# Row sums as a column of the value products in a three-stage decoder layer

## The diff under test

The value products are turned round: probabilities are the stationary operand, and the context, widened by a column of ones and one of zeros, the moving one (258 columns). So tokens lie on partitions, and column 256 holds the row sum. ScalarE copies the result to SBUF (`read_values`); TensorE transposes it in a new ring item "V"; ScalarE and VectorE halve the transposed values; the output products follow. GpSimd's additions and TensorE's products with ones go. The output products move from j = 2, 3 to j = 5, 6, and ScalarE reads the first two score groups of the next pair (AHEAD) during the pass over the current one.

```diff
+        pool.memset(keep["cNh"][0][:, :, D:D + 1].bitcast(F32), 1.0).then_inc(pad_set, 1)
+        pool.memset(keep["cNh"][0][:, :, D + 1:D + 2].bitcast(F32), 0.0).then_inc(pad_set, 1)
+        pool.memset(keep["cNl"][0][:, :, D:D + 2].bitcast(F32), 0.0).then_inc(pad_set, 1)
...
-    BANKS, RING = 3, 2
+    BANKS, RING, AHEAD = 3, 2, 2
...
     def before_scores(p, j):
 
         out = []
-        if j in (2, 3) and p >= 2:
-            out.append(("O", 2 * (p - 2) + j - 2, 0))
-        if p % 2 and j in (4, 6):
-            out.append(("X", (p + 1) // 2, (j - 4) // 2))
+        if j == 2 and p >= 2:
+            out.append(("V", p - 2, 0))
+        if p % 2 and j in (3, 4):
+            out.append(("X", (p + 1) // 2, j - 3))
+        if j in (5, 6) and p >= 2:
+            out.append(("O", 2 * (p - 2) + j - 5, 0))
         return out
...
-    values = [pA[:, 0:COLS], pR[:, 0, 0:COLS]]
+    values = [pA[:, 0:D + 2], pR[:, 0, 0:D + 2]]
...
-        def add_up(p, j):
...
-            acc = part[0:rows(j), 0:len(GROUPS[j])]
-            pool.tensor_tensor(acc, acc, new, ALU.add).then_inc(part_ready, 1)
...
-        def values_high(p):
+        def read_values(p):
 
             act.wait_ge(value_mm, NG * (p + 1))
             if p >= 1:
-                act.wait_ge(bank_full, place[("O", 2 * p - 1, 0)] + 1)
-            for ch in range(DC):
-                last = act.activation(vT[0][:, ch], values[ch], ACT.Copy)
-            last.then_inc(value_high, 1)
+                act.wait_ge(bank_full, place[("V", p - 1, 0)] + 1)
+                act.wait_ge(rinv_ready, p)
+            for t in range(2):
+                last = act.activation(vn[:, t], values[t], ACT.Copy)
+            last.then_inc(value_read, 1)
...
                 act.wait_ge(prob_low, NG * (p - 1) + j + 1)
-                act.wait_ge(part_ready, part_at(p - 1, max(j, 1)))
...
         for p in range(PAIRS):
-            if p >= 2:
-                values_high(p - 2)
             early, late = early_pieces(p), late_pieces(p)
             for j in range(NG):
                 for it in before_scores(p, j):
-                    if it[0] == "X":
+                    if it[0] != "O":
                         high(it)
-                read_scores(p, j)
+                if p == 0 or j >= AHEAD:
+                    read_scores(p, j)
...
+                if p >= 1 and j == 4:
+                    read_values(p - 1)
+                if p + 1 < PAIRS and j >= NG - AHEAD:
+                    read_scores(p + 1, j - NG + AHEAD)
...
-        def values_low(p):
...
-            dve.reciprocal(rinv[:, a:a + 2], sums).then_inc(row_dve, 1)
+            dve.reciprocal(rinv[:, a:a + 2], vn[:, :, D]).then_inc(rinv_ready, 1)
...
         for p in range(PAIRS):
-            if p >= 2:
-                values_low(p - 2)
...
-                for ch in range(DC):
-                    l = [c[b % 2][0:r, kt, ch * P:(ch + 1) * P] for c in (cNh, cNl)]
-                    m = [t[0:r, kt] for t in pT]
-                    pe.matmul(values[ch], l[0], m[0], start=(kt == 0), stop=False)
-                    pe.matmul(values[ch], l[0], m[1], start=False, stop=False)
-                    last = pe.matmul(values[ch], l[1], m[0], start=False, stop=(kt == CT - 1))
+                for t in range(2):
+                    l = [m[0:r, kt, t * P:(t + 1) * P] for m in pT]
+                    c = [m[b % 2][0:r, kt] for m in (cNh, cNl)]
+                    pe.matmul(values[t], l[0], c[0], start=(kt == 0), stop=False)
+                    pe.matmul(values[t], l[1], c[0], start=False, stop=False)
+                    last = pe.matmul(values[t], l[0], c[1], start=False, stop=(kt == CT - 1))
...
+            elif kind == "V":
+                pe.wait_ge(value_read, a + 1)
+                to = bank.rearrange("p (c n) -> p c n", n=COLS)
+                for t in range(2):
+                    for ch in range(DC):
+                        last = pe.transpose(to[:, ch, t * P:(t + 1) * P], vn[:, t, ch * P:(ch + 1) * P], ident[:])
             else:
-                pe.wait_ge(value_low, a // 2 + 1)
+                pe.wait_ge(bank_free, place[("V", a // 2, 0)] + 1)
...
-                if j == 4 and p >= 1:
-                    row_sums(p - 1)
```

More of the change, by code:

```diff
@@ L63, in context_pieces @@
         out.append((d["ctx"][b, t * P:(t + 2) * P, :].rearrange("(t p) d -> p t d", p=P),
-                    lambda s: raw[:, s].rearrange("p (t d) -> p t d", d=D), ch[par][:, t:t + 2], cl[par][:, t:t + 2]))
+                    lambda s: raw[:, s].rearrange("p (t d) -> p t d", d=D), ch[par][:, t:t + 2, 0:D], cl[par][:, t:t + 2, 0:D]))
     out.append((d["ctx"][b, (CT - 1) * P:CTX, :], lambda s: raw[0:CLAST, s, 0:D],
-                ch[par][0:CLAST, CT - 1], cl[par][0:CLAST, CT - 1]))
+                ch[par][0:CLAST, CT - 1, 0:D], cl[par][0:CLAST, CT - 1, 0:D]))
     return out
@@ L208, in gpsimd @@
             pool.tensor_tensor(wl[:, m], w[:, m], wh[:, m].bitcast(F32), ALU.subtract).then_inc(wl_pool, 1)
-        for m in (keep["cTh"][0], keep["cTl"][0]):
-            pool.memset(m[:, :, CTX:CPAD].bitcast(F32), 0.0).then_inc(pad_set, 1)
-        pool.wait_ge(pad_set, 2)
+        pool.memset(keep["cNh"][0][:, :, D:D + 1].bitcast(F32), 1.0).then_inc(pad_set, 1)
+        pool.memset(keep["cNh"][0][:, :, D + 1:D + 2].bitcast(F32), 0.0).then_inc(pad_set, 1)
+        pool.memset(keep["cNl"][0][:, :, D:D + 2].bitcast(F32), 0.0).then_inc(pad_set, 1)
+        pool.wait_ge(pad_set, 3)
         pool.wait_ge(ld_bout, 16)
@@ L613, in most_at @@
     def most_at(p):
-        return 3 * p + 1
+        return 2 * p + 1
     def diag_at(p):
-        return 3 * p + 2
-    def rinv_at(p):
-        return 3 * p + 3
+        return 2 * p + 2
     def turn_at(p):
-        return 3 * p + 1
+        return 2 * p + 1
     def shift_at(p):
[L626 to L635, removed]
+        return 2 * p + 2
     def rows(j):
@@ L662, in stage_attention @@
             ring += behind_values(p, j)
-    ring += [("O", TILES - 4, 0), ("O", TILES - 3, 0)]
+    ring += [("V", PAIRS - 2, 0), ("O", TILES - 4, 0), ("O", TILES - 3, 0)]
     for j in range(NG):
         ring += behind_values(PAIRS, j)
-    ring += [("O", TILES - 2, 0), ("O", TILES - 1, 0)]
+    ring += [("V", PAIRS - 1, 0), ("O", TILES - 2, 0), ("O", TILES - 1, 0)]
     place = {it: n for n, it in enumerate(ring)}
@@ L679, in stage_attention @@
     onesr = st.sb("onesr", [P, P], F32R)
-    part = st.sb("part", [P, 2, COLS])
-    total = st.sb("total", [P, COLS])
+    vn = st.sb("vn", [P, 2, D + 2])
     mx = st.sb("mx", [P, 2])
     rinv = st.sb("rinv", [P, TPB])
-    one = st.sb("one", [P, 1])
     stats = st.sb("stats", [P, TILES, 6])
@@ L689, in stage_attention @@
     pS, pA, pR = keep["pQ"], keep["pA"], keep["pR"]
-    values = [pA[:, 0:COLS], pR[:, 0, 0:COLS]]
+    values = [pA[:, 0:D + 2], pR[:, 0, 0:D + 2]]
     turned = pS[:, 3, 0:COLS].rearrange("p (t n) -> p t n", n=P)
     shift = pS[:, 3, COLS:2 * COLS]
-    sums = pS[:, 3, 0:2]
     gru = keep["gru"]
@@ L704, in stage_attention @@
         st.sem(n) for n in ("score_mm", "score_read", "row_dve", "row_mm", "shifted"))
-    raised, prob_high, prob_low, part_ready = (
-        st.sem(n) for n in ("raised", "prob_high", "prob_low", "part_ready"))
-    value_mm, value_high, value_low, x3_ready = (st.sem(n) for n in ("value_mm", "value_high", "value_low", "x3_ready"))
+    raised, prob_high, prob_low = (st.sem(n) for n in ("raised", "prob_high", "prob_low"))
+    value_mm, value_read, rinv_ready, x3_ready = (st.sem(n) for n in ("value_mm", "value_read", "rinv_ready", "x3_ready"))
     filled, ld_key, ld_bq = st.sem("filled"), st.sem("ld_key"), st.sem("ld_bq")
@@ L749, in half @@
             return (xT if a <= BATCH else xT1)[which][:, i], bank
+        if kind == "V":
+            return vT[which][:].rearrange("p c n -> p (c n)"), bank
         return qT[which][:, i], bank
@@ L758, in wait_overwrite @@
             eng.wait_ge(bank_full, place[("Q", a - 1, DC - 1)] + 1)
+        elif kind == "V" and a >= 1:
+            eng.wait_ge(bank_full, place[("O", 2 * a - 1, 0)] + 1)
         elif kind == "Q":
@@ L770, in sync @@
         sp.dma_start(keep["down"][:], d["downT"].rearrange("(k p) n -> p k n", p=P)).then_inc(ld_key, 16)
-        sp.wait_ge(filled, 3)
+        sp.wait_ge(filled, 2)
         for h in range(2):
@@ L782, in gpsimd, with sum_columns @@
         pool.memset(onesr[:].bitcast(F32), 1.0).then_inc(filled, 1)
-        pool.memset(one[:], 1.0).then_inc(filled, 1)
         pool.memset(key[:], 0.0).then_inc(filled, 1)
+        def sum_columns():
+            wait_recurrence(pool)
+            pool.memset(cNh[1][:, :, D:D + 1].bitcast(F32), 1.0).then_inc(filled, 1)
+            pool.memset(cNh[1][:, :, D + 1:D + 2].bitcast(F32), 0.0).then_inc(filled, 1)
+            pool.memset(cNl[1][:, :, D:D + 2].bitcast(F32), 0.0).then_inc(filled, 1)
         def roots(n, a, e):
@@ L801, in piece_low @@
```

(64 more changed lines are left out.)

## What the kernel has to compute

```python
x = x + recurrence(layernorm(x))
def attention(x, context, Wq, Wk, Wv):            # x (4, 512, 256), context (4, 1601, 256)
    q, k, v = x @ Wq.T, context @ Wk.T, context @ Wv.T
    attn = softmax(q @ k.T * 256 ** -0.5, axis=-1)
    return attn @ v
x = x + attention(layernorm(x), ctx, Wq, Wk, Wv)
x = x + product_key_ffn(layernorm(x))
```

## The kernel as it stood

| what | before |
| --- | --- |
| time, median of 3 runs | 465.51 us (465.25 to 466.52) |
| the profiled execution: its own time, span of the trace | 467.56 us, 465.8 us |
| busy TensorE, VectorE, ScalarE, GpSimd | 402.2, 359.4, 266.6, 301.9 us |
| GpSimd's additions of groups (the 48 of all pairs) | 10.4 + 59.6 us |
| VectorE's low halves of probabilities, 56 | 67.6 us, 1224 ns each |
| ScalarE's score reads, exponentials, high halves, 56 of each | 31.2, 33.2, 32.5 us |
| from 173 to 328 us of the span (five pairs): TensorE, VectorE, ScalarE, GpSimd busy; granted clock | 123.07, 113.29, 75.90, 88.05 us; 0.89 |

### Its profile

The page is one execution under the profiler, slowest core; times in us unless marked ns, Lnnn a source line. Parts: engine busy times, 40 slices in busy tenths (PEclk is TensorE's granted clock), DMA queues, the critical chain, the costliest instruction groups (busy, mean ns, idle before and its releaser), DMA issues.

```text
span 465.8 us, 8139 instructions
## 1 busy us (share of the span) xinstructions
PE 402.2 (86%) x2680; PEld 371.4 (80%) x2680; DVE 359.4 (77%) x1117; ACT 266.6 (57%) x567; POOL 301.9 (65%) x265
## 2 busy tenths in 40 slices
PE   6999999994968939979489698594899999999887
PEld 5888888984968929879489697593887899899876
DVE  4787968878796785867947858679359699989997
ACT  3886594545474454563823745336036698777753
POOL 1799998638396494483962955508002775989994
PEclk9999999995999978989869899798799999899999
DMA  7601321011402113022031120000000000000111
GB/s 247 218 2 42 76 68 30 10 62 44 120 23 75 27 45 117 2 55 70 23 93 46 46 78 1 0 1 0 1 1 24 1 1 1 13 24 25 34 36 56
DMA packets 19993, 21.39 MB, mean 46 GB/s; under 512 B 3180, under 2 KB 16624, under 8 KB 19952
## 3 DMA queue, kind: packets, MB, share of 16 engines
q1 hardware_dynamic: 18832, 19.96, 14.7%
q10 hardware_dynamic: 1120, 0.92, 0.6%
HBM read 18.78 MB, written 2.10 MB: 45 GB/s over the span
## 4 chain that ended last, share of the span: by engine, by line
PE 59%; DVE 21%; POOL 10%; issue 6%; ACT 3%; DMA 1%; SPq 0%; DVEq 0%; ACTq 0%; POOLq 0%
PE keep_pQ L75 9%; DVE att_pTl L1024 9%; PE keep_pQ L77 9%; PE keep_pQ L76 9%; POOL ffn_prod L1421 8%; DVE att_prob L1017 3%; PE context_pR L533 2%; PE context_pA L533 2%; PE context_pR L75 2%; POOL ffn_near L1489 2%; PE context_pR L76 2%; PE context_pR L77 2%; PE ffn_pK L1970 1%; PE context_pA L1193 1%; PE context_pA L1194 1%
## 5 line engine op out<-in xcount | busy, mean ns | idle before, releaser
L1024 DVE TENSOR_TENSOR att_pTl<-att_prob,att_pTh 128x512 fp32r<-128x512 f32 (+1 forms) x56 | 67.6, 1224 | 5.3 <-ACT att_pTh L886 5.3
L878 ACT ACTIVATE att_prob<-att_prob 128x512 f32<-128x512 f32 (+1 forms) x56 | 33.2, 597 | 57.1 <-DVE att_prob L1017 56.7
L814 POOL TENSOR_TENSOR att_part<-att_part,att_prob 128x512 f32<-128x512 f32 (+1 forms) x40 | 59.6, 1490 | 5.6 <-ACT att_prob L878 3.3
L871 ACT ACTIVATE att_prob<-keep_pQ 128x512 f32<-128x512 f32 (+1 forms) x56 | 31.2, 564 | 54.8 <-PE keep_pQ L77 54.2
L1421 POOL TENSOR_TENSOR ffn_prod<-ffn_first,ffn_near 128x1024 f32<-128x1024 f32 (+1 forms) x29 | 54.2, 1887 | 2.1 <-DVE ffn_first L1847 2.1
L992 DVE TENSOR_TENSOR att_most<-att_most,att_prob 128x512 f32<-128x512 f32 (+1 forms) x40 | 27.5, 688 | 31.6 <-ACT att_prob L871 31.4
L810 POOL TENSOR_TENSOR att_part<-att_prob 128x512 f32<-128x512 f32 x8 | 10.4, 1298 | 63.4 <-ACT att_prob L878 63.4
L75 PE MATMUL keep_pQ<-keep_qT0h,context_cTh 128*128 128x256 f32 (+1 forms) x104 | 32.2, 310 | 10.8 <-ACT att_prob L871 7.1
L75 PE MATMUL context_pR<-keep_WvTh,att_vTh 128*128 128x256 f32 x32 | 11.7, 365 | 32.8 <-DVE att_vTl L976 32.8
L75 PE MATMUL keep_pQ<-keep_qT0h,att_cTh 128*128 128x256 f32 (+1 forms) x104 | 32.6, 313 | 7.3 <-issue 7.3
L1017 DVE TENSOR_TENSOR att_prob<-att_prob,keep_pQ 128x512 f32<-128x512 f32 (+1 forms) x56 | 34.5, 640 | 4.8 <-PE keep_pQ L1166 4.8
(11 more groups left out here) (359 smaller groups left out, 1494.9 us busy)
## 6 DMA issues: line engine op xcount, KB each, us to landing
keep_raw<-in_ctxT SPq DMA_DIRECT2D x24, 256.0 KB, 2.6
keep_raw<-in_ctx SPq DMA_DIRECT2D x24, 256.0 KB, 2.8
out<-keep_x SPq DMA_DIRECT2D x16, 128.0 KB, 1.7
keep_x<-in_x SPq DMA_DIRECT2D x3, 512.0 KB, 10.0
gru_wout<-in_W_out SPq DMA_DIRECT2D x1, 512.0 KB, 8.1
keep_raw<-in_fWq SPq DMA_DIRECT2D x2, 256.0 KB
keep_raw<-in_ctxT SPq DMA_DIRECT2D x8, 32.5 KB, 3.4
keep_raw<-in_ctx SPq DMA_DIRECT2D x4, 65.0 KB
```

Source lines behind the costliest of these rows:

```text
L814: pool.tensor_tensor(acc, acc, new, ALU.add).then_inc(part_ready, 1)
L871: act.activation(prob[0:rows(j), GROUPS[j][0]:GROUPS[j][-1] + 1].rearrange("p c n -> p (c n)"), pS[0:rows(j), (NG * p + j) % BANKS, 0:n * ...
L878: act.activation(s, s, ACT.Exp, scale=ATT_SCALE).then_inc(raised, 1)
L1024: dve.tensor_tensor(pT[1][0:rows(j), which], prob[0:rows(j), which], pT[0][0:rows(j), which].bitcast(F32), ALU.subtract).then_inc(prob_low, 1)
```

## Forecast, written ahead of the run

No engine is full in mid-attention; a loop between VectorE's softmax pass, the values' low halves and TensorE's output products and scores bounds a pair. 465.5 - 33 - 4 + 5 gives about 433.5 us; predicted 433, between 419 and 450.

## Timing with the edit

Faster: a run takes 6.6% less time than it did.

| what | before | after |
| --- | --- | --- |
| time, median of 3 runs | 465.51 us | 437.46 us (432.9 to 439.64) |
| ratio, 95% interval | | 0.9341 (0.9254 to 0.9428) |
| span of the profiled execution | 465.8 us | 435.7 us |
| low halves of probabilities, 56 | 67.6 us, 1224 ns each | 42.4 us, 761 ns each |
| GpSimd busy | 301.9 us | 225.2 us |

The ratio is taken over the two undisturbed runs of after (432.9 and 437.46 us) and those of before. Three views of the profile after answer to the rows of before. First the waits: engine, tile, line, releaser; us in total, times, longest us.

What follows compares the result with a forecast made beforehand.

Steps and rivals of the forecast that it cites:

- The loop over the values' low halves: Mid-attention: TensorE's output products wait for VectorE's value low halves, VectorE for scores behind them; 32.8 us, broken by the change.
- What that is worth: Attention periods: breaking the loop saves about 5 to 6 us in each of six, some 33 us.
- The reading ahead: Attention, next pair's scores: two groups read ahead, part of the change said to save some 33 us; no size alone.
- The contention with GpSimd: VectorE's softmax pass: without GpSimd's sums, 0.5 us a pair, 4 us in all; ScalarE then sets the pace.
- The costs: Added to the total: 2 us for the longer tail and some 3 for the ordering, 5 us together.
- a longer tail: Cost term: the longer tail adds 2 us.
- the ordering: Cost term: the ordering adds some 3 us.
- the turned products: TensorE, each pair: four new transposes and 258 columns for 256 add about 0.6 us, mostly inside its waits.
- The other side: Slower case: ScalarE's in-order reads hold back its high halves, seven periods grow 1.5 us each, 476 us; chance slower 0.05.

## Looking back

### Why the time fell, and where the prediction held and failed

**The main cause is that GpSimd no longer adds up the rows.** With these sums alone left out of the kernel before, and its order kept, it took 446.76 us against 466.38: 19.6 us of the 28.4 that the sums and the order give together (438.01 us). With the new order already in place, leaving them out was worth 21.9 (459.89 to 438.01). No wait in the attention of before names GpSimd as what ended it. What the sums did was slow VectorE: its low halves of the probabilities, which read two SBUF tiles, took 1215 ns beside them and 744 without, while the subtractions in the same passes that read one operand from PSUM stayed at 679 and 681 ns. The pass of VectorE over a pair, from its first subtraction of the maximum to its last low half, shrank from 81.4 to 69.5 us in pairs 1 to 6, in the first and the last pair by another 1.7 and 3.2, which makes 16.8 of the 19.6 us. The next pair's work waits for the end of the pass, and the way from there to the next pass stayed nearly as long (105.5 and 103.0 us over those six pairs), so this went to the time.

The Trainium skill, GPSIMD Engine Reference, section 1 (Specifications), says that GpSimd shares its SBUF interfaces with VectorE and names contention with VectorE's instructions that have two SBUF inputs. By that rule, the trace agrees: 1215 against 744 ns for two SBUF inputs, 679 against 681 for one.

**TensorE's clock** changed along with this, and no run holds it apart. Before, TensorE did nothing from 227.0 to 235.2 us; the granted clock fell inside that wait to its lower level, 1.2 GHz, and the next products ran at it until 239.9. The columns are the stretch, its length, busy us and instructions of TensorE, its weight loads, VectorE, ScalarE and GpSimd, the granted clock (0.50 is 1.2 GHz, 1.00 is 2.4), and the transfers:

```profile
227.00:235.20 8.20, 0.04 (x2) 0.04 (x1) 8.20 (x13) 5.48 (x13) 7.98 (x6) 0.66 0.24 64
235.20:239.90 4.70, 4.70 (x22) 4.70 (x23) 0.45 (x1) 0.49 (x1) 3.61 (x4) 0.50 0.24 63
239.90:247.00 7.10, 7.10 (x63) 7.10 (x63) 5.09 (x12) 4.37 (x10) 2.90 (x3) 1.00 0.39 118
```

The same score products (six groups of 104) kept TensorE busy for 190.2 us before, 186.9 with the sums left out, 194.5 with the new order alone, 184.9 with both and 185.1 in the kernel after. By these figures, as an estimate, some 3 us of the 19.6 can be the clock, and it can have taken some 4 us from what the order alone brought.

**The total** was forecast as 433 us, between 419 and 450; it came to 437.46.

**The loop over the values' low halves.** The step said that TensorE's wait for the low halves of the values, 32.8 us, would be broken by the new order. The wait did fall to 4.4 us. The way from the end of a pass to the end of the maxima was forecast as some 7 us in place of 14; in the last full period it was 10.6 in place of 16.0, so the 14 was too low as well.

**What that is worth** was the step that failed: 33 us were counted for the order, as 5 to 6 us in each of six periods. With the order of after alone, GpSimd's sums kept, the kernel took 459.89 us, 6.5 less than before. Most of the wait was not removed but moved. VectorE ends its pass, then writes the normalised input, and in that kernel TensorE stood 16.8 us before the transposes of this input. Between the passes the old wait had been 24.3 us, in three long waits and a short one and not in six periods; the other 8.5 us lie behind the last pass, and 8.4 of them stayed. I had looked at one releaser of TensorE's wait, where the second one, the end of the same pass, was behind it.

**The reading ahead** of two score groups, a part of that step, is worth nothing: without it the kernel with the new order took 459.62 us (459.89 with it), and the kernel after 437.53 (437.46). With the sums in place it shortens the way between the passes and lengthens the pass, by 10 us each over six pairs: ScalarE reads those scores before its last high half, and VectorE's waits for the high halves are 16.7 us with the reading ahead and 6.5 without.

**The contention with GpSimd** was seen in the rows, with its right sign, and mis-sized: 4 us were counted, 19.6 measured by itself. One of its rows was misplaced: the maximum of 0.69 us at 301.05 lies before GpSimd's idle time, which starts at 302.90; the one at 303.63, inside it, took 0.69 too. The argument was that ScalarE would set the pace of the pass and swallow the gain. In after VectorE does wait 19.3 us for ScalarE's high halves, and the passes of pairs 1 to 6 shrank by only 4.2 us against before. But the order by itself lengthened them by 10.0 us; under the new order, taking the sums out cut them from 91.3 to 78.9 us. Comparing before with after hid this, and only the one-edit kernels show it.

So the total came out near by luck: the overrated order (33 for 6.5 us) and the underrated sums (4 for 19.6) offset each other in large part, and the rest is made up by 2.3 us from having both and 5 us of costs that did not show.

**The costs.** Five us were counted, 2 for a longer tail and 3 for the ordering; the turned products were to lie mostly inside TensorE's waits. The kernel with the new order and without the sums, but with the old products, took 438.01 us, no different from after within the spread of its runs. No run shows the 3 us for the ordering. The tail did not grow: from the last pair's first subtraction to the next stage's first normalisation it is 34.8 us before (313.03 to 347.87) and 33.1 after (284.64 to 317.77).

**The other side**, ScalarE's reads holding back its high halves until the kernel is slower, happened in part: with the order alone the six passes took 10.0 us longer. The ways between them shortened by 15.3, so it did not decide the time.

What stays open is what the additions of before would cost in the kernel after. Additions put back in thirds, on a buffer that nobody waits for, brought it to 451.79 us, yet the eight passes stayed at 98.1 us against 97.5. The additions delayed GpSimd's context pieces, and three of VectorE's maxima, held up for 4.7 to 5.0 us each beside five such pieces in a row, make up 12.3 us.

### What to carry to other kernels

An elementwise job on an otherwise idle GpSimd is not free where VectorE works on two SBUF operands at the same time: compare VectorE's time for one shape beside GpSimd's work and without it, and count the difference as chain time if VectorE's pass is the chain. Look at the longest instruction of a group too, as a mean can hide three that stood still. Before counting a long wait as gain, look for what the waiting engine will meet next: if it hangs on the same event, the wait only moves. When two effects are changed together, a difference of two traces can give each the other's share; run each edit by itself.

### What the runs showed of the hardware

The slowing goes both ways: where additions were put back into the kernel after, one of 128x170 took 0.95 us beside a low half of VectorE and 0.47 in a pause of it. The Trainium skill, SBUF — State Buffer, section Who interferes with whom, describes the SBUF ports that the two engines share as a lock that one instruction holds for its whole length; that both sides grew in these traces agrees with it, though shared bandwidth would also make both grow. A VectorE maximum with two SBUF operands did not come between GpSimd's pieces either: in that run one took 4.96 us beside five pieces in a row, where the median is 0.69, so it was held up for longer than one piece, 5.78 / 5 = 1.16 us. VectorE's subtractions with one operand in PSUM did not grow beside GpSimd: their means are 678 to 681 ns in before, after and the kernels with the sums left out, the order changed, or additions put back.
